# Delta steps: filter products and a value tap placed inside the two dense sets of the chunk inverse

### What is the reference?

```python
q, k, v, z = jnp.split(x @ W_in, 4, axis=-1)
b, a = jnp.split(x @ W_ba, 2, axis=-1)
qkv = conv4(concat(q, k, v))           # four taps per channel, causal
q, k, v = split(silu(qkv))             # 16 heads of 64
beta = sigmoid(b); g = -A * softplus(a + dt_bias)
q = l2norm(q) * 64 ** -0.5; k = l2norm(k)
def step(S, inp):                      # one token
    qt, kt, vt, gt, bt = inp
    S = S * exp(gt)
    pred = einsum('bhk,bhkv->bhv', kt, S)
    S = S + einsum('bhk,bhv->bhkv', kt, (vt - pred) * bt)
    return S, einsum('bhk,bhkv->bhv', qt, S)
y = rms_normed(y) * norm_w * silu(z)
return y @ W_o
```

### What does the change do?

TensorE's first dense set is cut into halves of eight heads, with filter product 0 between them. The second set is split by kind: all the products `joined` (w4 with tt), with tap 0 of the value projection's second half between their halves, then filter product 2, then all the products `joined_back` (tt with w4), and then the other three value taps. Before, the two kinds alternated head by head, and filter product 2 and the four taps followed. ScalarE takes filter product 2 before it copies `t4` instead of after. No product is added or left out.

```diff
--- before.py
+++ after.py
@@ -1445,6 +1445,8 @@
                         act.wait_ge(sem("ks"), carries(p, u))
                     silu_conv(p, u, 0)
                     take_conv(p, u, 1)
+                if conv:
+                    take_conv(p, u, 2)
                 if now:
                     act.wait_ge(sem("t4_sum"), i + 1)
                     for b, w in BLOCKS:
@@ -1454,7 +1456,6 @@
                                               ACT.Copy, scale=-1.0)
                     last.then_inc(sem("tt4_ready"), 1)
                 if conv:
-                    take_conv(p, u, 2)
                     silu_conv(p, u, 1)
                 if far:
                     act.wait_ge(sem("kq_ready"), ready_kq(p, u + 2, 1))
@@ -1562,11 +1563,39 @@
                                              state[pair_of(g), b, j, :], start=True, stop=True)
                 return last
 
-            def project_v(p, u, m):
-                for t in range(TAPS):
+            def project_v(u, m, taps):
+                for t in taps:
                     last = pe.matmul(pa[:, B + m, :], hs[:, u % 2, t, :], wv[:, t, cols(m)],
                                      start=(t == 0), stop=(t == TAPS - 1))
-                last.then_inc(sem("v_sum"), 1)
+                if TAPS - 1 in taps:
+                    last.then_inc(sem("v_sum"), 1)
+
+            def fourths(u, m):
+
+                for h in range(HH * m, HH * m + HH):
+                    for b, w in BLOCKS:
+                        rows = rows_of(b, w)
+                        last = pe.matmul(pb[rows, 0, h * SB:(h + 1) * SB], at[rows, u % 2, h, HB * w:HB * w + HB],
+                                         ti[rows, h, HB:HB + SB], start=True, stop=True)
+                return last
+
+            def joined(m):
+
+                for h in range(HH * m, HH * m + HH):
+                    for b, w in BLOCKS:
+                        rows = rows_of(b, w)
+                        last = pe.matmul(pb[rows, 1, (DH + h) * SB:(DH + h + 1) * SB], w4[rows, h, :],
+                                         tt[rows, h, HB * w + SB:HB * w + HB], start=True, stop=True)
+                return last
+
+            def joined_back(m):
+
+                for h in range(HH * m, HH * m + HH):
+                    for b in SEQS:
+                        rows = rows_of(b, 0)
+                        last = pe.matmul(pb[rows, 0, (DH + h) * SB:(DH + h + 1) * SB], tt[rows, h, 0:HB], w4[rows, h, 0:SB],
+                                         start=True, stop=True)
+                return last
 
             def turn_keys(u):
                 for j in range(DJ):
@@ -1606,20 +1635,17 @@
                     hold(sem("ti_loaded"), 16 * 6 * (i + 1))
                     if past:
                         hold(sem("x_used"), i - 1 + X_AHEAD)
-                    for h in range(DH):
-                        for b, w in BLOCKS:
-                            rows = rows_of(b, w)
-                            last = pe.matmul(pb[rows, 0, h * SB:(h + 1) * SB], at[rows, u % 2, h, HB * w:HB * w + HB],
-                                             ti[rows, h, HB:HB + SB], start=True, stop=True)
-                    last.then_inc(sem("w4_sum"), 1)
+                    fourths(u, 0)
                 if cv:
                     conv(p, u, 0)
+                if now:
+                    fourths(u, 1).then_inc(sem("w4_sum"), 1)
                 if then:
                     if isinstance(p, int) and not now:
                         pe.wait_ge(sem("weights_ready"), 1)
                     hold(sem(f"hs_loaded{(u + 1) % 2}"), 16 * TAPS * 2 * ((NCH // 2) * p + (u + 1) // 2 + 1))
                     hold(sem("qk_read"), 2 * k + 2)
-                    project_v(p, u + 1, 0)
+                    project_v(u + 1, 0, range(TAPS))
                 if cv:
                     conv(p, u, 1)
                 if now:
@@ -1628,20 +1654,18 @@
                     if then:
                         hold(sem("tq_ready"), k + 1)
                         hold(sem("n4_ready"), k + 1)
-                    for h in range(DH):
-                        for b in SEQS:
-                            rows = rows_of(b, 0)
-                            last = pe.matmul(pb[rows, 0, (DH + h) * SB:(DH + h + 1) * SB], tt[rows, h, 0:HB], w4[rows, h, 0:SB],
-                                             start=True, stop=True)
-                        for b, w in BLOCKS:
-                            rows = rows_of(b, w)
-                            last = pe.matmul(pb[rows, 1, (DH + h) * SB:(DH + h + 1) * SB], w4[rows, h, :],
-                                             tt[rows, h, HB * w + SB:HB * w + HB], start=True, stop=True)
-                    last.then_inc(sem("t4_sum"), 1)
+                    joined(0)
+                if then:
+                    project_v(u + 1, 1, (0,))
+                if now:
+                    joined(1)
                 if cv:
                     conv(p, u, 2)
-                if then:
-                    project_v(p, u + 1, 1)
+                if now:
+                    joined_back(0)
+                    joined_back(1).then_inc(sem("t4_sum"), 1)
+                if then:
+                    project_v(u + 1, 1, (1, 2, 3))
                 if now:
                     hold(sem("t4_ready"), i + 1)
                     for h in range(DH):
```

### What did one profiled run look like?

One profiled execution on the slowest core, in us unless ns is written; L12 is line 12 of the kernel. 1 busy time (PEld: TensorE's weight loads), 2 busy tenths in 40 slices (PEclk: granted clock), 3 DMA queues, 4 the chain that ended last, 5 costly groups with the idle time before them and its releaser, 6 DMA issues. The chain is left out here.

```text
span 4653.3 us, 163745 instructions
## 1 busy us (share of the span) xinstructions
PE 3861.4 (83%) x66245; PEld 2812.4 (60%) x66245; DVE 3117.4 (67%) x6104; ACT 1733.8 (37%) x3495; POOL 1595.7 (34%) x2519
## 2 busy tenths in 40 slices
PE   6999999866648998989988989989899998588860
PEld 4666666533326776767776767767677766455530
DVE  3777777747746676767666766767677654288858
ACT  1222222224423343444443433434444432277750
POOL 1333333311004454444444444544444443100001
PEclk6998999988858999999999999999999987699975
DMA  0222222136522222222222222222222221111105
GB/s 25 44 47 46 55 56 49 42 84 155 158 65 49 42 56 41 47 51 48 50 47 49 48 49 40 57 42 47 51 48 49 49 47 26 55 27 28 28 18 149
DMA packets 695281, 251.77 MB, mean 54 GB/s; under 512 B 529368, under 2 KB 660128, under 8 KB 694176
## 3 DMA queue, kind: packets, MB, share of 16 engines
q1 hardware_dynamic: 694560, 241.62, 23.7%
HBM read 154.63 MB, written 86.79 MB: 52 GB/s over the span
## 5 line engine op out<-in xcount | busy, mean ns | idle before, releaser
L1373 POOL TENSOR_TENSOR d_f<-d_ms,d_mhalf 128x16 f32<-128x16 f32 x64 | 239.5, 3742 | 965.1 <-DVE d_ms L1807 965.1
L1567 PE MATMUL d_pa<-d_wv,d_hs 128*128 128x512 f32 x1024 | 517.6, 652 | 0.9 <-DVE d_qk L1778 0.4
L1761 DVE SCALAR_TENSOR_TENSOR d_acc<-d_pa,d_cq,d_acc 128x512 f32<-128x512 f32 x576 | 431.7, 750 | 95.2 <-ACT d_acc L1406 80.3
L1383 POOL TENSOR_TENSOR d_prod<-d_ablk,d_tblk 128x15 f32<-128x15 f32 (+7 forms) x960 | 342.5, 357 | 218.5 <-DMA d_ablk<-a_blocks 147.9
L1387 POOL TENSOR_TENSOR d_tblk<-d_tblk,d_prod 128x28 f32<-128x28 f32 (+7 forms) x896 | 336.4, 375 | 70.8 <-POOL d_prod L1383 0.2
L1567 PEld LDWEIGHTS d_pa<-d_wv,d_hs 128*128 128x128 f32 x1024 | 219.5, 215 | 232.1 <-issue 220.2
L1542 PE MATMUL d_pa<-d_hq,d_wqk 128*128 128x259 f32 x768 | 255.4, 462 | 81.4 <-DVE d_acc L1761 58.0
L1406 ACT ACTIVATE d_acc<-d_pa,d_cq 128x512 f32<-128x512 f32 x192 | 131.9, 687 | 420.8 <-PE d_pa L1542 418.0
L262 POOL TENSOR_TENSOR a_act<-a_act,a_cws 128x512 f32<-128x512 f32 x128 | 166.8, 1316 | 310.2 <-DMA a_cws<-cw_rows 165.3
L1580 PEld LDWEIGHTS d_pb<-d_of_head,d_sqT 128*128 128x128 f32 x2048 | 246.2, 196 | 39.2 <-issue 39.0
L1370 POOL TENSOR_TENSOR d_nr<-d_n,d_half_power 128x16 f32<-128x16 f32 x64 | 188.0, 2938 | 193.8 <-DVE d_n L1846 179.8
(11 more groups left out here) (371 smaller groups left out, 9418.3 us busy)
## 6 DMA issues: line engine op xcount, KB each, us to landing
a_cws<-cw_rows SPq DMA_DIRECT2D x32, 1024.0 KB, 10.5
decays<-g_dec SPq DMA_DIRECT2D x16, 2048.0 KB, 7.3
d_dd<-decays SPq DMA_DIRECT2D x64, 512.0 KB, 4.3
d_hs<-h_t SPq DMA_DIRECT2D x512, 32.0 KB, 2.2
t_blocks<-d_tblk SPq DMA_DIRECT2D x128, 128.0 KB, 1.7
a_blocks<-d_at SPq DMA_DIRECT2D x512, 16.0 KB, 1.9
d_ablk<-a_blocks SPq DMA_DIRECT2D x64, 128.0 KB, 2.1
d_tt<-t_blocks SPq DMA_DIRECT2D x512, 16.0 KB
```

What stands on the lines that cost most here:

```text
L1373: pool.tensor_tensor(f[:, :], ms[:, :], mhalf[:, :], ALU.pow).then_inc(sem("f_ready"), 1)
L1383: link(pool.tensor_tensor(prod[:, 0:n, 0:s + 1], ablk[:, s, s + 1:SB].unsqueeze(2).to_broadcast([P, n, s + 1]), tblk[:, 0, s, 0:s + 1].uns ...
L1567: last = pe.matmul(pa[:, B + m, :], hs[:, u % 2, t, :], wv[:, t, cols(m)], start=(t == 0), stop=(t == TAPS - 1))
L1761: last = dve.scalar_tensor_tensor(out=own, in0=raw(e)[:, :, t:t + QT], scalar=cq[:, t, col:col + 1], in1=own, op0=ALU.mult, op1=ALU.add)
```

### How long did it take before?

| | |
|---|---|
| Time, median of 3 | 4655.11 us (4639.43 to 4656.45) |
| Profiled execution | 4655.05 us, span 4653.3 us |
| TensorE matmul busy | 3861.4 us (83%) |
| TensorE weight load busy | 2812.4 us (60%) |
| VectorE busy | 3117.4 us (67%) |
| ScalarE busy | 1733.8 us (37%) |
| GpSimd busy | 1595.7 us (34%) |

### Faster or slower?

Faster: a run takes 1.6% less time than it did.

The changed kernel takes 4568.59 us (median of 4 runs, 4556.55 to 4579.48), the kernel before 4655.78 us beside it: 87 us less between the medians. The ratio on record is 0.984, 95% interval 0.982 to 0.987. The profiled executions (spans of 4653.3 and 4554.8 us) are 98.5 us apart; 88.5 us of that lies in the 61 delta steps that follow step 0, measured from the first product of `kkq` in one step to that in the next.

The account below looks back on a forecast made before the run. TensorE was taken to set the pace, about 40.5 us a step, with stalls from late instructions. Gains of 29 and 25 us (54) less 10 us gave about 45 us less: 4610 us, range 4570 to 4655.

Parts of the forecast that it names:

- If the missing instructions arrive at the same moment, a stall in a second half shrinks by what now runs ahead of it: TensorE's two dense sets: inserted wide products shorten late-instruction stalls in second halves, 54 us in all.
- 29 us were counted for the first set and 25 for the second: Dense-set stalls: 26 times 1.1 us taken back in the first; 25 of 38 us in the second.
- The share past the middle: First dense set: about 60% of its 43 waits between 1500 and 4000 us assumed to lie in the second half.
- the change removes no work: TensorE's delta phase: the change only puts a filter product between each set's halves and a value tap in the second.
- The later end of the second set costs 10 us through VectorE and ScalarE: Second set ends about 2 us later, delaying ti; ScalarE's w5 copy may slip 0.1 to 0.2; 10 us over 64 steps.
- The forecast's own 2629.3 us: VectorE writes ti from about 2629.3 instead of 2628.22; filter block 2 ends near 2632.5, just ahead of conv 3.
- The rival, stalls that merely move on and 4687 us: Stalls move to the next dense set, later ti and tt copies cost 0.5 us in 64 steps; slower over 0.5%: 0.09.

### Why the prediction came true, and where its sum did not

The forecast was 4610 us (4570 to 4655) for a kernel that took 4568.6 us in one set of runs, 87 us under the kernel before: the direction and the mechanism held, but the gain forecast, 45 us, was half of the one between the medians. The time lies 1.4 us under the lower end of the range, less than the spread of its four runs (4556.6 to 4579.5 us).

**Main cause.** Before the change, TensorE stood still inside its dense sets of tiny products because instructions came late, 61 us in the first set and 38 us in the second between 1500 and 4000 us. With wide products among the tiny ones these became 17 and 2 us. Filling these stalls, and the clock that no longer fell behind them, is the main cause of the shorter time; what the cuts themselves cost took about half of it back, by the sum below. That it is the arrival of instructions is shown by moving the program: 64 semaphore increments ahead of the old loop moved the long stalls by 32 records, a record being a weight load and a product, and cost 111 us; 256 put the stalls back to their records and left 4661 us. The long stalls of one loop turn are multiples of 256 instructions apart, and all 46 of them in 59 steps end 1.2 to 1.6 us after a packet of 256 instructions has landed.

**"If the missing instructions arrive at the same moment, a stall in a second half shrinks by what now runs ahead of it."** It held, and better than its sum: 29 us were counted for the first set and 25 for the second, and over 59 steps the stalls fell by 43 and 33 us. The share past the middle was set too low, at 60%: 30 of the 31 stalls over 0.9 us in the first set stood before record 86 of 128 or later, and 88% of the set's idle time in the delta phase lay past the middle. Those of the second stood, but for one, before its very last record, where both inserted pieces now run ahead.

**Left out: the clock.** An idle gap of 3 us was followed by products at the lower clock; a filter product took 2.07 instead of 1.11 us. Over 59 steps TensorE was busy at that level for 196 us before and for 55 us after. Half of the difference, 70 us, is what products at double speed can give back, an estimate from those two sums. With the price of the cuts it is one of two large terms that the sum left out.

**Left out: the price of cutting.** I wrote that the change removes no work and charged nothing for the cuts. The steps of chunk 5, which had no long stall, went from 35.28 to 36.53 us on average. Cutting the first set alone makes such a step 0.5 us longer: 0.2 us of it is a second idle gap before a wide product, 0.2 us more goes to the value projection and 0.1 us to the set. Splitting the second alone costs 0.6 us: 0.3 us in the set, where one kind of product alone runs at 19 ns a record and the other at 11, and 0.4 us in the value projection, half of which now runs in two pieces, and 0.1 us less elsewhere. 1.25 us in each of 59 steps is 74 us; a step of chunk 7 grew by 1.06 us, which would make 63. With the cut made only in chunks that stalled, the kernel takes 4536.7 us. The Trainium skill, page "TensorEngine Tiling (Array Packing)", section "Key Properties", says that a change of tiling mode drains TensorE. The trace agrees only in part: a wide product behind the first set waits 0.2 us, one behind the products of the second set does not wait, and no run here measured a switch by itself. Why the gap stands at the one place and not at the other is open.

The sum for 59 steps is then -76 us of stalls, +74 us of cuts, and -70 us of clock by the estimate, -72 together; the traces give -79. The two omissions nearly cancelled, so that the forecast came closer than its reasoning deserved; that was luck.

**"The later end of the second set costs 10 us through VectorE and ScalarE."** Too much. The second set ends 2.5 us later in a step without stalls (9.12 us behind the start of the value projection, not 6.60), but VectorE writes `ti` only 0.2 to 0.6 us later: before the change it was still at the filter of block 1 for about 2 us when the set ended. The forecast's own 2629.3 us had it 1.1 us later, while it said that the set ends 2 us later. TensorE's wait for ScalarE's copy of `w5` was 35.0 us before and 34.7 after, and filter product 3 does not wait for the filter. That holds only since ScalarE's order was changed too. With that one part put back, TensorE waited 52 us for filter block 2, and the kernel took 4612.6 us.

**The rival, stalls that merely move on and 4687 us,** did not come. But it is real in small: with the two kinds of product alternating again in the second set, the piece from the value projection to `w5` was 0.4 us shorter in steps without stalls, yet the whole took 4569.7 us, no less, with 10 us more of stalls over 59 steps and 41 us more at the lower clock.

Open is why only some of the borders inside a dense set stall, and how far instructions are fetched ahead. With 192 increments ahead of the old order (4750.3 us) stalls stood at some of the places named beforehand and at others that nobody had named.

### What carries over to other kernels?

Idle time put down to "issue" amid hundreds of tiny products is worth a look at its place: if it recurs at the same record and its distances are multiples of 256 instructions, instructions are late, and a wide product from elsewhere, placed ahead of it, fills the gap and keeps the clock up. Put such cuts only where stalls are, for each cut cost 0.5 to 0.6 us a step here, and change the order of the engines that consume the moved products with it. And before crediting a change of 1 or 2% to its idea, run both kernels behind a few dozen spare instructions: here the place alone was worth 2.3%.

### What did the runs show of the hardware?

- 64 spare instructions, run once, ahead of a loop changed the time of an untouched 4.65 ms kernel by 2.3%; 256 by 0.3%.
- Instruction packets of 16.4 KB take 0.8% of the 16 DMA engines' time, yet a late one held TensorE for up to 3.0 us in the dense sets, and in the step shown the lower clock behind it cost about 2 us more.
- Products of 32 rows and 16 columns ran at 11 ns a record when they came from four row blocks in turn (64 in 0.73 us), and at 19 ns from two (64 in 1.19 us). Twice the columns from two row blocks took no longer: 64 records with 32 columns in 1.20 us.
- The products of keys with the state, ahead of `kkq`, stood idle for "issue" 12 times between 1500 and 4000 us, up to 4.4 us each: 35.9 us before and 35.6 us after. The change does not touch these. Behind 128 spare instructions the changed kernel had 6 of them, 20.4 us.
